# Values of two batches in three rounded products, in layers 2 and 3 of a four-layer cross-attention and expert stack

## What was changed

- In layers 2 and 3, from batch 4 on, the values of two neighbouring batches are made together: 128 keys stand as the stationary side, and each bank is three rounded products (low keys with high `N`, high keys with low `N`, high with high) in place of two unrounded products of 64 keys each. A bank then holds one head parity of both batches, and ScalarE copies it out in two pieces of 64 partitions. Tile 6 makes all four banks of the first pair; tiles 8 to 26 (even) make two each, and tile 28 none. The second bank comes behind the output product.
- The high and low parts of the keys and of `N` are made at tiles 0 to 3 (ScalarE and VectorE), in the SBUF of the split expert weights. So those weights, all but the shared experts', are split in the feed-forward of layer 2, by ScalarE and VectorE instead of GpSimd.
- The ring of values grows over the SBUF into which the attention weights of layer 3 are loaded, so these are loaded after the last output of layer 2.
- GpSimd rounds the quantized weights at tiles 22 to 30 of layer 3 instead of 19 to 27.

```diff
+PAIRED_FROM = 2
+HIGH_AT, LOW_AT = {0: (0,), 1: (1,), 2: (2,)}, {1: (0,), 2: (1,), 3: (2,)}
...
+def pair_banks(l, t):
+
+    if l < 2 or not isinstance(t, int) or t % 2 or not PAIRED_FROM <= t // 4 + 1 < BATCHES // 2 or t < 4 * PAIRED_FROM - 2:
+        return []
+    halves = (0, 1) if t == 4 * PAIRED_FROM - 2 else (t % 4 // 2,)
+    return [(t // 4 + 1, half, e) for half in halves for e in range(2)]
+
+
+def by_batch(l, b):
+    return l < 2 or b < 2 * PAIRED_FROM
...
         V = arena[:, 8192:10240].rearrange("p (n c) -> p n c", n=2)
+        V_pairs = arena[:, 8192:12288].rearrange("p (q b c) -> p q b c", q=2, b=2)
         wq_in = arena[:, 10240:11264]
...
+        N_high, N_low = ([w[:, 1280 * k:1280 * k + 8 * D].rearrange("p (h d) -> p h d", d=D) for k in range(2)] for w in (w_high, w_low))
+        keys_high, keys_low = (v.rearrange("p a t -> p (a t)") for v in (xh, xl))
+        parted = [(keys_high[0:DC + 1, :], keys_low[0:DC + 1, :], ctxT[0:DC + 1, :])] + [
+            tuple(v.rearrange("p h d -> p (h d)")[0:DC + 1, :] for v in (N_high[k], N_low[k], N[:, 8 * k:8 * k + 8, :])) for k in range(2)]
+        routed2 = [(w_high[:, 1280 * n:1280 * n + 1024], w_low[:, 1280 * n:1280 * n + 1024],
+                    moe2_in[:, n, 0:8, :].rearrange("p e n -> p (e n)")) for n in range(2)]
...
+                if l == 3:
+                    sp.wait_ge(s.out_done, a.tile0)
...
-                    if 0 <= t + 2 < {1: 8, 2: 10}[a.l]:
-                        n = t + 2
+                    if 0 <= t + 2 < {1: 8, 2: 2}[a.l]:
+                        n = t + 2 if a.l == 1 else 5 * t + 14
...
-                    if a.l == 3 and 19 <= t < 28:
-                        round_weights(t - 19)
+                    if a.l == 3 and 22 <= t < 31:
+                        round_weights(t - 22)
...
# ScalarE, in the step of a tile
+                    banks = pair_banks(a.l, t)
+
+                    def paired(bank):
+                        pair, half, e = bank
+                        done(act, s.v_done, a.fill0 + 4 * pair + 2 * half + e)
+                        if half == 0 and e == 0:
+                            done(act, s.out_done, a.tile0 + 4 * pair - 5)
+                        for n in range(2):
+                            ins = act.activation(V_pairs[64 * e:64 * e + 64, (pair + 1) % 2, n, BANK * half:BANK * half + BANK],
+                                                 GV[64 * n:64 * n + 64, :], ACT.Copy)
+                        ins.then_inc(s.v_evac, 1)
+
                     def filled(k):
 
+                        if banks:
+                            paired(banks[k])
+                            return
...
                     filled(a.halves - 1)
                     if routed:
                         route_exponential(a.l, t)
+                    if len(banks) == 4:
+                        paired(banks[2])
+                        paired(banks[3])
+                    if a.l > 1 and t in HIGH_AT:
+                        for n in HIGH_AT[t]:
+                            high, _, src = parted[n]
+                            act.wait_ge(s.gu_done, k_end if a.l == 3 else k0[2])
+                            act.wait_ge(s.n_evac, a.mn0 + 2)
+                            act.wait_ge(s.add_row_made, 2 * a.l)
+                            act.activation(high, src, ACT.Copy).then_inc(s.high_made, 1)
...
# ScalarE, in the feed-forward of layer 2
+                    if l == 2 and n in (1, 2):
+                        w_part, _, src = routed2[n - 1]
+                        act.wait_ge(s.v_done, ATTN[3].fill0)
+                        act.wait_ge(s.f2_loaded, 32)
+                        act.activation(w_part, src, ACT.Copy).then_inc(s.high_made, 1)
...
# VectorE, at the end of a step
+                    if a.l > 1 and t in LOW_AT:
+                        for n in LOW_AT[t]:
+                            high, low, src = parted[n]
+                            dve.wait_ge(s.high_made, PARTED0[a.l] + n + 1)
+                            dve.tensor_tensor(low, src, high.bitcast(F32), ALU.subtract).then_inc(s.low_made, 1)
...
# VectorE, in the feed-forward of layer 2
+                    if l == 2 and n in (2, 4):
+                        w_part, w_rest, src = routed2[n // 2 - 1]
+                        dve.wait_ge(s.high_made, SLOTS + 3 + n // 2)
+                        dve.tensor_tensor(w_rest, src, w_part.bitcast(F32), ALU.subtract).then_inc(s.low_made, 1)
...
# TensorE, in the step of a tile
+                    def paired(bank):
+                        pair, half, e = bank
+                        if half == 0 and e == 0:
+                            pe.wait_ge(s.low_made, PARTED0[a.l] + 3)
+                        if banks[0] == bank:
+                            done(pe, s.g_evac, a.gfill0 + a.halves * min(2 * i + r // 2 + 2, BATCHES - 1) + a.halves - 1)
+                        done(pe, s.v_evac, a.fill0 + 4 * pair + 2 * half + e - 1)
+                        out = GV[:, :].rearrange("p (c d) -> p c d", d=D)
+                        at = slice(group_at(a.l, pair) * P, group_at(a.l, pair) * P + P)
+                        high, low = (v[half][0:DC + 1, :, :].rearrange("p (c e) d -> p e c d", e=2)[:, e, :, :] for v in (N_high, N_low))
+                        mm(out, keys_low[0:DC + 1, at], high, stop=False)
+                        mm(out, keys_high[0:DC + 1, at], low, start=False, stop=False)
+                        mm(out, keys_high[0:DC + 1, at], high, start=False).then_inc(s.v_done, 1)
...
                     else:
-                        fill(a.halves - 1)
+                        if not banks:
+                            fill(a.halves - 1)
                         if is_tile(t):
                             output()
+                        for bank in banks[1:]:
+                            paired(bank)
```

More of the change, by code:

```diff
@@ L246, in __init__ @@
         self.rowsT_done = sem("rowsT_done")
-        self.rows_high = sem("rows_high")
-        self.rows_low = sem("rows_low")
+        self.high_made = sem("high_made")
+        self.low_made = sem("low_made")
         self.weights_copied = sem("weights_copied")
@@ L543, in flamingo_program @@
         slot_w = sb("slot_w", [P, 2, 4, P], F32R)
+        N_high, N_low = ([w[:, 1280 * k:1280 * k + 8 * D].rearrange("p (h d) -> p h d", d=D) for k in range(2)] for w in (w_high, w_low))
+        keys_high, keys_low = (v.rearrange("p a t -> p (a t)") for v in (xh, xl))
+        parted = [(keys_high[0:DC + 1, :], keys_low[0:DC + 1, :], ctxT[0:DC + 1, :])] + [
+            tuple(v.rearrange("p h d -> p (h d)")[0:DC + 1, :] for v in (N_high[k], N_low[k], N[:, 8 * k:8 * k + 8, :])) for k in range(2)]
+        PARTED0 = {2: SLOTS, 3: 2 * SLOTS + 5}
+        routed2 = [(w_high[:, 1280 * n:1280 * n + 1024], w_low[:, 1280 * n:1280 * n + 1024],
+                    moe2_in[:, n, 0:8, :].rearrange("p e n -> p (e n)")) for n in range(2)]
         ffn_tiles = {1: 8, 2: 10}
@@ L783, in split_weights @@
                         w = (moe1 if a.l == 1 else moe2_in)[:, 0:2, :, :].rearrange("p a e n -> p (a e n)")
-                        split(w_high[:, cols], w_low[:, cols], w[:, cols], s.w_split, 16 * (a.l - 1) + 2 * n)
+                        split(w_high[:, cols], w_low[:, cols], w[:, cols], s.w_split, 16 * (a.l - 1) + 2 * (t + 2))
                 def step(t, r, i, between=None):
@@ L840, in split_tokens @@
                 par = g % 2
+                if l == 2 and g < 2:
+                    pool.wait_ge(s.v_done, ATTN[3].fill0)
                 pool.wait_ge(s.xT2_evac, TILES * l + 4 * g + 4)
@@ L847, in slots @@
                 pool.wait_ge(s.slots_step, 10 * l)
+                if l == 2:
+                    pool.wait_ge(s.low_made, SLOTS + 5)
                 for j in range(SLOTS):
@@ L1075, in filled @@
                         b = 2 * i + (r + 2) // 2
-                        if not is_batch(b):
+                        if not is_batch(b) or not by_batch(a.l, b):
                             return
@@ L1169, in high @@
                     done(act, s.slot_gu, J - 2)
-                    act.activation(xs_high[:, j % 2, :], turn_bank(j), ACT.Copy).then_inc(s.rows_high, 1)
+                    act.activation(xs_high[:, j % 2, :], turn_bank(j), ACT.Copy).then_inc(s.high_made, 1)
                 last_route_exponential(l)
-                for d in part(l, False):
+                for n, d in enumerate(part(l, False)):
                     one(d)
+                    if l == 2 and n in (1, 2):
[3 more added lines that the diff above has]
+                        act.activation(w_part, src, ACT.Copy).then_inc(s.high_made, 1)
                     if d.g == 6 and d.e in FOLD_EXPERT:
@@ L1900, in low @@
                     J = SLOTS * (l - 1) + j
-                    dve.wait_ge(s.rows_high, J + 1)
-                    dve.tensor_tensor(xs_low[:, j % 2, :], turn_bank(j), xs_high[:, j % 2, :].bitcast(F32), ALU.subtract).then_inc(s.rows_low, 1)
```

(23 more changed lines are left out.)

## The computation

```python
for l in (0, 1, 2, 3):
    x = x + tanh(g_xattn[l]) * xattn_l(layernorm(x), ctx)
    x = x + tanh(g_ffn[l]) * ffn_l(layernorm(x))

def _L2_xattn_ref(x, context, Wq, Wk, Wv, Wo, bo):      # layer 3: with ln and a mask
    q, k, v = split(x @ Wq), split(context @ Wk), split(context @ Wv)
    attn = jax.nn.softmax(jnp.einsum('bhnd,bhmd->bhnm', q, k) * SCALE, axis=-1)
    out = jnp.einsum('bhnm,bhmd->bhnd', attn, v)
    return out.reshape(B, N, HEADS * DIM_HEAD) @ Wo + bo

def _L2_ffn_ref(x, gate_w, gate_bias, w1, w3, w2, sw1, sw3, sw2):
    scores = softmax(xt @ gate_w.T); _, idx = top_k(scores + gate_bias, 2)
    for e in range(8):
        y = y + gate_e[:, None] * ((silu(xt @ w1[e].T) * (xt @ w3[e].T)) @ w2[e].T)
    z = silu(xt @ sw1.T) * (xt @ sw3.T) @ sw2.T
    return y + z
```

## Where the time went without the edit

| | |
|---|---|
| time, median of 3 | 1145.2 us (1144.75 to 1145.28) |
| profiled execution, its own time | 1146.26 us |
| its span | 1144.5 us |
| mean granted clock of TensorE | 0.954 |
| PE / DVE / ACT / POOL busy, share of the span | 92% / 77% / 52% / 55% |
| PE busy, 540 to 660 us (attention of layer 2) | 120.0 of 120.0 us |
| PE busy, 900 to 980 us (attention of layer 3) | 80.0 of 80.0 us |
| ACT / DVE / POOL busy, 940 to 980 us | 27.3 / 33.7 / 30.4 of 40 us |
| PE busy, 980 to 1020 us | 38.5 of 40 us |

### Profiler output for the unedited kernel

How to read it: one execution, slowest core, us unless ns; L and a number is a source line. 1 busy time by engine, 2 the same in 40 slices (tenths; PEclk the granted TensorE clock), 3 DMA queues, 4 the chain that set the end, 5 groups by cost and what they waited for, 6 DMA issues and landing times. The chain is left out here.

```text
span 1144.5 us, 23633 instructions
## 1 busy us (share of the span) xinstructions
PE 1048.6 (92%) x7372; PEld 760.3 (66%) x7372; DVE 885.4 (77%) x2332; ACT 593.1 (52%) x1234; POOL 628.8 (55%) x942
## 2 busy tenths in 40 slices
PE   7999977999998899999999998999999999999754
PEld 5666565566666679957777776678985767766623
DVE  3888856899998668677778887666766888878597
ACT  3555532666554235455555553234526666766476
POOL 2445545543255655278767767862406777787310
PEclk8999988899998799999999999999999999999985
DMA  8997020000000026500000000114600000000002
GB/s 218 389 400 305 1 84 1 1 2 2 2 28 25 31 72 162 153 17 22 22 20 19 24 22 25 33 39 109 160 10 19 20 21 22 19 16 1 1 0 74
DMA packets 71555, 74.16 MB, mean 65 GB/s; under 512 B 9866, under 2 KB 57492, under 8 KB 71316
## 3 DMA queue, kind: packets, MB, share of 16 engines
q1 hardware_dynamic: 65300, 60.13, 16.5%
q0 software_dynamic: 6144, 12.64, 3.8%
HBM read 26.97 MB, written 45.78 MB: 64 GB/s over the span
## 5 line engine op out<-in xcount | busy, mean ns | idle before, releaser
L1312 DVE TENSOR_REDUCE nmax<-S 128x16 f32<-128x1024 f32 (+1 forms) x128 | 139.3, 1088 | 77.9 <-PE S L2064 50.5
L813 POOL TENSOR_TENSOR arena<-arena,zinv 128x1024 f32<-128x1024 f32 (+1 forms) x96 | 154.9, 1614 | 63.3 <-DVE zinv L1406 62.7
L2064 PEld LDWEIGHTS OX<-arena,pT 128*128 128x128 f32 x1280 | 150.8, 192 | 45.5 <-issue 44.8
L2064 PE MATMUL OX<-arena,pT 128*128 128x128 f32 x1280 | 165.5, 281 | 5.2 <-ACT pT L1010 5.2
L1010 ACT ACTIVATE pT<-PT 128x512 f32<-128x512 f32 x224 | 123.7, 596 | 59.0 <-PE PT L2165 58.3
L1372 DVE TENSOR_TENSOR arena<-S,nmax 128x1024 f32<-128x1024 f32 (+1 forms) x128 | 135.9, 1062 | 0.3 <-PE PT L2165 0.3
L2165 PE MATMUL PT<-ident,arena 128*128 128x128 f32 x896 | 125.4, 281 | 8.6 <-POOL arena L813 8.3
L2165 PEld LDWEIGHTS PT<-ident,arena 128*128 128x128 f32 x896 | 102.7, 144 | 40.8 <-POOL arena L813 30.9
L1024 ACT ACTIVATE arena<-arena 128x1024 f32<-128x1024 f32 (+1 forms) x128 | 120.9, 945 | 16.1 <-DVE arena L1372 15.0
L756 POOL TENSOR_TENSOR inverse<-moments,eps 128x2 f32<-128x2 f32 (+1 forms) x111 | 21.8, 197 | 189.6 <-DVE moments L1367 136.3
L764 POOL TENSOR_TENSOR inverse<-inverse,neg_half 128x2 f32<-128x2 f32 (+1 forms) x148 | 99.0, 669 | 11.8 <-POOL inverse L756 0.2
(11 more groups left out here) (392 smaller groups left out, 2422.9 us busy)
## 6 DMA issues: line engine op xcount, KB each, us to landing
x_sorted<-q_in SPq DMA_DIRECT2D x37, 387.0 KB, 5.1
y_sorted<-q_in SPq DMA_DIRECT2D x37, 384.0 KB, 4.8
arena<-x_sorted SPq DMA_DIRECT2D x62, 129.0 KB, 2.5
y_sorted<-arena SPq DMA_DIRECT2D x62, 128.0 KB, 2.1
x<-in_x SPq DMA_DIRECT2D x4, 512.0 KB, 7.2
out<-x SPq DMA_DIRECT2D x8, 256.0 KB, 2.3
moe_flat<-y_sorted,pos POOLq DMA_INDIRECT x96, 2.6
moe_flat<-in_L_gate_up_T SPq DMA_DIRECT2D x1, 1280.0 KB, 7.9
```

The lines of the kernel that those rows point to most:

```text
L813: pool.tensor_tensor(pr, pr, z, ALU.mult).then_inc(s.probs_done, 1)
L1312: dve.tensor_reduce(nmax[:, p, 0:H], S[p][:, 0:W].rearrange("p (h k) -> p h k", h=H), AX.X, ALU.max, negate=True).then_inc(s.max_done, 1)
L2064: return pe.matmul(out, lhsT, rhs, start=start, stop=stop)
```

## Expected

The prediction took TensorE to bound the attention of layers 2 and 3. Its terms, 1 + 5 + 8 - 4 - 2.5 + 1 = +8.5 us, rounded down for slack, gave 1153 us, between 1142 and 1163.

## On the chip

Run time went up by 2.5%.

The changed kernel takes 1174.7 us (median of 4 runs, 1172.2 to 1176.1) against 1145.2 us: the ratio is 1.0253, 95% interval 1.023 to 1.0277, so it is slower by about 29 us.

What follows compares the result with a forecast made beforehand.

Steps and rivals of the forecast that it cites:

- A bank of three rounded products is 0.70 us, the saving 0.63 us in an even tile: Attention, layers 2 and 3: a tile with two new banks drops two of 1.01 us and gains two of 0.70.
- A hole of 0.7 us before the even output: Even tiles: TensorE idles about 0.7 us behind ScalarE's copies, so nothing is gained; layer 2 +1 over ten tiles.
- In layer 3 ScalarE starts the next tile late, and the odd tile waits 0.5 us: Layer 3: ScalarE's 1.34 us of idle doesn't absorb the delay, the odd tile's second bank waits; +5 over ten tiles.
- Tile 6 costs 4 us in each layer: Four banks through one PSUM bank: two ScalarE waits of about 1.2 us and a 0.7 stall, against 2.0 us removed.
- Tile 28 loses its banks, 2 us less each: Tile 28 makes no banks of values: -2 us in each of layers 2 and 3.
- The rounding of weights moved, 2.5 us less: Later rounding ends the GpSimd-bound tiles, whose multiplies start 7.8 us apart instead of 6.6: -2.5 us.
- The rest of the change is worth nothing between the layers: Feed-forward: the expert weights split there lie beside TensorE's work, 0 us.
- The splits at tiles 0 to 3 cost 1 us: Tiles 0 to 3: splitting keys and values on ScalarE and VectorE costs +1 us.
- The range: Whole kernel: +8.5 us, 1153 us between 1142 and 1163; chances 0.17 faster, 0.08 the same, 0.75 slower.

## Looking back

### Why the prediction was right in direction and wrong in size

The kernel was forecast slower, 1153 us within 1142 to 1163, and it takes 1174.7. The main cause of the outcome is the one that was forecast, but it costs nearly three times as much (16 us in the two layers instead of 6): the second bank of values stands behind the output product, while ScalarE now spends two copies, 1.20 us together, between the first bank and the turned probabilities that the output reads. With only that bank put back in front of the output the kernel took 1147.5 us, 27 us less; with only the two copies made one (which leaves the values mixed) it took 1148.6 us; with no batch paired, and all the rest of the change in place, 1147.7 us.

Point by point:

- **A bank of three rounded products is 0.70 us, the saving 0.63 us in an even tile.** Nearly right: from the start of the first to the start of the next work it is 0.78 us, and TensorE's busy time fell by 19 us. The saving could not be kept, as TensorE was no longer the last to be ready.
- **A hole of 0.7 us before the even output.** This step failed in size: the hole is 1.12 us, in the paired even tiles of both layers. The sum had 1.08 us for the two copies, 0.6 for the first turned half and nothing for the hand-overs, less 1.0 us of turning. The 1.08 us was read from two copies of 128 partitions, which overlap by 0.1 us; the two of 64 take 1.20. The first turned half takes 0.60, the three hand-overs 0.20 (0.04, 0.02 and 0.14), and the turning ends 0.88 us after the bank: 1.20 + 0.60 + 0.20 - 0.88 = 1.12. In layer 2 two tiles grew by 0.4 us instead of 0.1, so 4.2 us instead of 1.
- **In layer 3 ScalarE starts the next tile late, and the odd tile waits 0.5 us.** The mechanism was right, and the wait 0.65 us. Both holes together, less the saving, are 0.49 + 0.65 = 1.1 us; two tiles grew by 1.2 us instead of 0.5, in ten pairs of tiles some 12 us instead of 5. The stretch shows 10.0 us, since the rounding moved away from GpSimd's full tiles gives back 2.0 of them.
- **Tile 6 costs 4 us in each layer.** Wrong in size: 5.9 and 7.3 us. The two waits of 1.28 us on the one PSUM bank were in the sum, the clock was not. Behind these waits TensorE was granted 0.50 of full speed over 5 us in layer 3, which is the lower level, 1.2 GHz, and 0.57 over 4 us in layer 2, most of it at that level; in layer 3 the scores took 3.6 us instead of 1.9. With small products put in the waits, the clock stayed at 1.00 and both steps fell to 11.7 us, 4.5 and 4.9 more than before: without the clock the forecast of 4 was nearly right. The Trainium skill says in "TensorE: Matmul & The Clock Gate", section "What's actually happening", that the throttled clock is the default and activity releases it; these windows agree. The whole kernel took 1173.3 us with these products, 1.4 less, which its spread from run to run (about 4 us) doesn't tell from nothing.
- **Tile 28 loses its banks, 2 us less each.** Wrong: 0.6 us. Where TensorE's 2 us of products were, it now waits: in layer 3 it stands 1.64 us before tile 28's output, since ScalarE is still late from the second bank of tile 26; with that bank in front of the output it stands 1.28 us for GpSimd's multiply of the probabilities instead (0.27 in the kernel before), and the stretch takes 11.6 us either way.
- **The rounding of weights moved, 2.5 us less.** Nearly right where it was looked for: 2.0 us less with no batch paired. But 1.4 us came back behind the last tile, and that wasn't in the sum: GpSimd now rounds 1.65 us between its last two multiplies of probabilities, which start 4.49 us apart instead of 2.64, and TensorE waits for the last one.
- **The rest of the change is worth nothing between the layers.** This step put a term at nothing that is not: +3.4 us. It looked at the splits of the expert weights, which do hide, and passed over the later load. Its four transfers (1.8 MB) are issued at 722.7 to 725.9 us, beside GpSimd's scatters of rows, and GpSimd then waits 3.36 us for a scatter to land. With the load held back further that wait vanished and TensorE reached the new weights, a 9.4 us wait for their arrival left out, 58.3 us after the last score maximum of layer 2 instead of 61.8, 58.6 in the kernel before. That run loaded too late and took 1183.2 us, so a total with only the collision removed was not measured.
- **The splits at tiles 0 to 3 cost 1 us.** Right: the steps of tiles 2 and 3 take 0.2 us more in layer 2 and 0.9 in layer 3, in the changed kernel and with no batch paired alike. The longer stretches hide it: the changed kernel is 0.4 us ahead at tile 8 of layer 2 and 0.9 us faster from tile 0 to 8 of layer 3, but it was ahead by 1.0 us before layer 2's attention began, and the kernel before ran 1.7 us slower at tile 2 of layer 3, where the profiled execution was granted 0.68 of full speed instead of 1.00. Other kernels with the same code there show either. A further 0.4 us in layer 2, from the maximum of tile 7 to that of tile 8, stands in every changed kernel and is unexplained.
- **The range.** 8.5 us were forecast and 29.8 are in the two traces. Beyond the sum are the holes of both layers (+10.2: 4.2 and 12 against 1 and 5), tile 6 (+5.2: 13.2 against 8), tile 28 (+2.8: -1.2 against -4), the collision (+3.4) and the rounding (+1.9: -0.6 against -2.5); the two stretches with the splits are 2.3 less (-1.3 against 1), by 2.7 us that the change doesn't explain. The misses fell on one side and were not independent, since the first three all follow from TensorE ceasing to be the bound.

What the pairing can give was seen too. With the bank in front of the output, two tiles take 13.5 us in layer 2 and 12.9 in layer 3, against 13.8 and 13.2 with no batch paired: 4.9 us less over tiles 9 to 29 of the two layers (5.7 but for one step of 7.2 us behind tile 6). Tile 28 without its banks gives 1.2 us more. Tile 6 takes 9.4 and 9.5 us there instead of 6.8 and 6.9, 5.4 us more. So gain and cost cancel, and the two kernels took 1147.5 and 1147.7 us.

The Trainium skill, in "Perfetto Trace Analysis", section "Optimizing Scalar/DVE Operations", says that ScalarE's operations carry an overhead for each instruction, and that grouping can raise throughput if the engine is saturated. ScalarE was not (54% busy), but two copies in place of one still stood in TensorE's way here. In the trace halving the partitions did not shorten a copy: 64 partitions of 512 took 0.59 us, 128 partitions 0.60.

### What to carry to other kernels

When work is taken from a saturated engine, write out the order of both engines around each handover buffer: a product that looks like load may be the filler under which another engine copies, and here moving it cost 27 us, where the cheaper products save 4.9 in the same tiles. Count an evacuation by its instructions, not by its elements, and several banks through one PSUM buffer as a serial chain, with the clock that its idle time costs. When a load is moved to make room, look up which small transfers run at its new place, and who waits for them.

### What the runs showed of the hardware that was not expected

- Cutting a ScalarE copy of a PSUM bank by partitions doubles its cost: 1.20 us for two of 64 partitions, 0.60 for one of 128. Two copies of 128 into `pT` back to back took 1.08.
- Two gaps of 1.28 us, 1 us of products between them and a gap of 1.12 us shortly before, came ahead of the lower clock (0.57 and 0.50 granted) in both layers; in the kernel with one such gap at tile 6, windows of 10 us over the same tile show 1.00. At tile 2 of layer 3 one and the same gap of 1.49 us was followed by a granted clock of about 0.7 in three profiled kernels and of 1.00 in five.
- Holding the clock up won 3.8 us in two steps, and yet the kernel's time (1173.3 against 1174.7 us) can't be told from the one without, as such slow stretches come and go elsewhere.
- A scatter of rows that GpSimd doesn't wait for at the same point of the kernel before kept it waiting 3.36 us while 1.8 MB of weights were being loaded.
